# A two-layer graph network with expert layers on one core: node features in a buffer of their own, weights loaded beside the node table, and smaller tiles at three places

## The chip, the core and the metric

The kernel runs on one core of a Trainium2 chip. Its time is the device time of one execution in microseconds. Engines are named as the profile names them: PE is TensorE (PEld its weight load), DVE is VectorE, ACT is ScalarE, POOL is GpSimd, SP is SyncE; SP computes nothing here and only issues transfers.

## What is computed

There are 6,250 nodes with 256 features (x), 106,250 edges sorted by their destination node, and two layers. Each layer adds to x first a graph term, then a mixture of eight experts, each on the layer-normed x. Cut to what matters:

```python
# layer 0, graph term
msg = feat[src] * eweight                      # feat = layernorm(x), 256 wide
agg = segment_sum(msg, dst); deg = segment_sum(1, dst)
x = x + concat([agg / max(deg, 1), feat]) @ W.T + b
# layer 0, experts: 8 of 256 -> 512 -> 256, combined by the top two gate weights
h = relu(einsum('td,edh->teh', layernorm(x), W1) + b1)
x = x + einsum('ted,te->td', einsum('teh,ehd->ted', h, W2) + b2, combine)
# layer 1, graph term: h = relu(layernorm(x) @ Wp.T + bp), 128 wide
agg = sqrt(segment_sum(edge_vals * (h ** 2)[src], dst))
x = x + h @ W1.T + b1 + agg @ W2.T + b2
# layer 1, experts: 8 of 256 -> 256 -> 256 with gelu, every expert computed for every token
```

Layer 1 gathers rows of all nodes, so its first gather comes after the last node of layer 0.

## The kernel before

**Table.** In the first stage x (6.4 MB) is loaded to the chip in seven pieces, layer-normed (DVE for the statistics, ACT for the scaling), and split into a float16 value and a float16 remainder; POOL makes the remainder (L563). SP stores the halves to a table in memory (L442, `t0_store`), because gathers read rows of memory. x lies during this in the start of `wbuf`, the buffer that later holds the expert weights (`x0`). Hence SP issues the two weight loads of layer 0 (4 MB each, L475 and L476) only behind the last table store.

**Graph sums.** The edges are cut into 208 groups of 512. For each group POOL issues four indirect DMAs (L593), each of which fetches 128 rows of the table by their source index into a ring of 4 groups (layer 0) or 8 groups (layer 1). DVE builds one-hot matrices of the destinations (L1092, L1093; `onehots`), PE multiplies them with the gathered rows (L668, L670, L672 in layer 0, L676 in layer 1), and DVE adds the window of 40 nodes to the sums (L1124, L1126; `add_windows`). A ring place is free again when PE has used it.

**Tiles.** Nodes are worked in tiles of up to four blocks of 128 (49 blocks). `ENDS` gives the sizes at the front and the end of each layer; what is between is made of fours. Before, both layers have eleven tiles of 512 nodes, then 256, 256 and 128. A tile has `M` steps, 32 in layer 0 and 16 in layer 1. In step n PE makes 128 hidden features of an expert (L686, into `psH`) and multiplies earlier ones down (L717, into `psY`); ACT applies the activation (L1476, `active`), DVE scales by the gate weight (L1287), ACT rounds to float16 (L1484, `hidden_high`), DVE makes the remainder (L1293, `hidden_low`). Around the steps a tile has work of its own: linear layers (L781), transposes, layer norms, gates.

**Order of the work.** Every engine's program is written out step by step. The groups of tile 0 are summed in a prologue ahead of the first step; those of a tile t > 0 are laid by `place` and `plan` into the last steps of tile t-2 (from step `turn`) and the first of tile t-1, in proportion to step lengths. For t = 1 there are four places in the prologue (`begun`), each with weight `LEAD`. In layer 0 this gives 19 groups for tile 0 and 7 more that are begun ahead of the first step; 26 groups stand before it. Layer 1 has 19 and 16.

The prologue of a layer also prepares the weights, at the groups of tile 0 that the `at_` lists name: the largest magnitude of each of four pieces (`magnitudes`, DVE, L980), then `scales` (which also makes the bias rows `b2` and only then signals `scales_ready`), then each of 16 matrices in turn in two halves: ACT makes the high one (L1489, `matrix_high`), DVE the low one (L1034, `matrix_low`). The parts are written over the raw weights with one slot of distance, and so the high part of matrix k waits for the low part of k-1:

```python
def matrix_high(l, k):
    wait(act, l.w_lo, k)
    f(l.part(k, 0), l.raw(k), ACT.Copy, scale=...).then_inc(l.w_hi, 1)
```

The float32 weights of layer 1 are loaded by SP once layer 0 has used its hidden features for the last time (`hid_used`), ahead of the last tile's results.

## Time and profile before

| | |
|---|---|
| median of 3 runs | 3165.16 us (3151.24 to 3171.52) |
| the profiled execution | 3155.42 us; its span 3153.5 us |
| PE, PEld busy | 2363.2 us, 1403.0 us |
| DVE busy | 1814.1 us |
| POOL busy | 1685.7 us, of it 1656.0 in 1,664 indirect DMAs |
| ACT busy | 1132.0 us |
| mean granted clock of PE | 0.898 of full speed |
| stages, cut at the first activation of each layer | table to 81 us, prologue 0 to 264, layer 0 to 1769, prologue 1 to 2012, layer 1 to the end |

The profiled execution is 1.9 us longer than its span. "remote" and "another core or an unknown queue" are releases for which the profile found no sender; on a single core they are late releases of its own engines or queues. "issue" is time in which an engine waited for nothing that the profile shows.

### The profile page before, as it was taken

The page shows a single profiled execution, that of the slowest core. Times are in us where ns is not written, and L with a number is a line of the kernel's source. Part 1 is how long each engine was busy: PE and PEld are TensorE (multiplying, and loading weights), DVE is VectorE, ACT ScalarE, POOL GpSimd, SP SyncE. Part 2 cuts the span into 40 slices and gives each one's busy share as a digit, 9 for nine tenths or more (in the row PEclk, how much of TensorE's full clock was granted, in tenths as well). Part 3 has the DMA queues.
Part 4 walks back from the last instruction along what each step waited for, and adds up shares of the span by engine and source line. Part 5 has one row for each costly group of instructions (what it writes and reads, how often), then busy time and mean ns, then how long its engine had stood idle before and what let it go on. Part 6 is the DMA issues. An engine that isn't in the chain of part 4 may idle for free.

```text
span 3153.5 us, 44173 instructions
## 1 busy us (share of the span) xinstructions
PE 2363.2 (75%) x16195; PEld 1403.0 (44%) x16325; DVE 1814.1 (58%) x4532; ACT 1132.0 (36%) x1835; POOL 1685.7 (53%) x1678
## 2 busy tenths in 40 slices
PE   0136989988989999899999424577777677877897
PEld 0123444544544445444568423344444444444556
DVE  8454767666767667676767323245444444544566
ACT  3022343433443434434556301133333232323356
POOL 3656555564565555644330367666666666666620
PEclk9997999999999999999999655688887888888899
DMA  6532233232332332322220212122212222122210
GB/s 217 200 90 86 81 91 90 85 94 79 93 94 82 92 91 84 101 71 81 71 59 10 97 42 58 44 55 60 62 51 53 62 60 62 50 56 60 54 31 18
DMA packets 115779, 237.82 MB, mean 75 GB/s; under 512 B 30291, under 2 KB 69453, under 8 KB 115045
## 3 DMA queue, kind: packets, MB, share of 16 engines
q0 software_dynamic: 66560, 163.68, 19.0%
q1 hardware_dynamic: 48996, 71.26, 6.6%
q8 instruction: 129, 2.11, 0.3%
q14 instruction: 94, 0.76, 0.1%
HBM read 209.16 MB, written 25.67 MB: 74 GB/s over the span
## 4 chain that ended last, share of the span: by engine, by line
PE 43%; DVE 18%; another core or an unknown queue 17%; issue 14%; ACT 5%; DMA 1%; POOL 1%; DVEq 0%; ACTq 0%; SPq 0%; POOLq 0%
PE psH L686 16%; PE psY L717 15%; PE psM L781 4%; PE psE L676 3%; DVE hsc L1293 3%; DVE hid L1287 3%; ACT hid L1476 2%; PE psE L668 2%; ACT hsc L1484 1%; DVE acc L1126 1%; DVE mag L980 1%; DVE wbuf L1034 1%; PE psE L672 1%; PE psE L670 1%
## 5 line engine op out<-in xcount | busy, mean ns | idle before, releaser
L593 POOL DMA_INDIRECT ring<-table,src_s x1664 | 1656.0, 995 | 1287.7 <-issue 609.5
L717 PE MATMUL psY<-hsc,wbuf 128*128 128x512 f16 (+2 forms) x4032 | 952.9, 367 | 280.9 <-DVE acc L1126 157.0
L686 PE MATMUL psH<-xnT,wbuf 128*128 128x512 f16 (+2 forms) x4032 | 938.2, 369 | 44.6 <-issue 32.7
L1476 ACT ACTIVATE hid<-psH,b,scl 128x512 f32<-128x512 f32 (+2 forms) x672 | 486.0, 723 | 1074.9 <-PE psH L686 521.0
L1287 DVE TENSOR_TENSOR hid<-hid,psC 128x512 f32<-128x512 f32 (+2 forms) x672 | 415.9, 619 | 590.9 <-ACT hid L1476 304.6
L717 PEld LDWEIGHTS psY<-hsc,wbuf 128*128 128x128 f16 x4032 | 390.8, 101 | 759.2 <-DVE acc L1126 197.1
L686 PEld LDWEIGHTS psH<-xnT,wbuf 128*128 128x128 f16 x4032 | 382.3, 103 | 380.4 <-issue 107.9
L1293 DVE TENSOR_TENSOR hsc<-hid,hsc 128x512 f16<-128x512 f32 (+2 forms) x672 | 416.0, 619 | 0.4 <-ACT hsc L1484 0.3
L1484 ACT ACTIVATE hsc<-hid 128x512 f16<-128x512 f32 (+2 forms) x672 | 381.4, 568 | 28.5 <-DVE hid L1287 28.1
L676 PEld LDWEIGHTS psE<-ohbuf,ring 128*128 128x128 f32 x1664 | 262.5, 230 | 59.5 <-issue 22.0
L676 PE MATMUL psE<-ohbuf,ring 128*128 128x40 f32 x1664 | 251.5, 308 | 41.7 <-DMA ring<-table,src_s 20.4
L1126 DVE TENSOR_TENSOR acc<-acc,psE 128x120 f32 (+1 forms) x416 | 98.4, 237 | 300.9 <-remote 207.0
L643 PE MATMUL psY<-ones_h 128*128 128x1 f16 x92 | 15.8, 185 | 260.2 <-DVE ohbuf L1093 119.3
L1124 DVE TENSOR_TENSOR acc<-acc,psE 128x80 f32 x208 | 48.9, 235 | 207.7 <-remote 157.2
L668 PE MATMUL psE<-ohbuf,ring 128*128 128x80 f16 x1664 | 140.9, 203 | 26.9 <-DMA ring<-table,src_s 25.8
L668 PEld LDWEIGHTS psE<-ohbuf,ring 128*128 128x128 f16 x1664 | 125.4, 103 | 44.1 <-DMA ring<-table,src_s 26.0
L670 PE MATMUL psE<-ohbuf,ring 128*128 128x40 f16 x1664 | 137.8, 189 | 0.1
L643 PEld LDWEIGHTS psY<-ones_h 128*128 128x128 f16 x92 | 11.5, 127 | 269.5 <-DVE ohbuf L1093 120.6
L670 PEld LDWEIGHTS psE<-ohbuf,ring 128*128 128x128 f16 x1664 | 118.9, 98 | 23.0 <-issue 4.9
L1489 ACT ACTIVATE wbuf<-wbuf,scl 128x1024 f16<-128x1024 f32 (+1 forms) x32 | 29.9, 935 | 252.4 <-issue 126.3
L1093 DVE TENSOR_TENSOR ohbuf<-ohbuf,wpair 128x320 f16<-128x320 f16 x208 | 102.5, 493 | 7.1
L781 PE MATMUL psM<-gnn_w,aggs 128*128 128x256 f32 x294 | 83.9, 395 | 7.8 <-DVE aggs L1148 4.6
(161 smaller groups left out, 1863.1 us busy)
## 6 DMA issues: line engine op xcount, KB each, us to landing
ring<-table,src_s POOLq DMA_INDIRECT x1664
wbuf<-w_in SPq DMA_DIRECT2D x2, 4096.0 KB, 15.7
wbuf<-x_in SPq DMA_DIRECT2D x7, 896.0 KB, 12.5
table<-ring SPq DMA_DIRECT2D x7, 896.0 KB, 3.6
feat<-table SPq DMA_DIRECT2D x11, 512.0 KB
xin<-x_in SPq DMA_DIRECT2D x11, 512.0 KB
x_d<-x SPq DMA_DIRECT2D x11, 512.0 KB
xin<-x_d SPq DMA_DIRECT2D x11, 512.0 KB
```

Of the source, the lines that this page charges most:

```text
L593: pool.indirect_dma_start(out=l.ring[:, g % l.R, k, :], out_offset=None, in_=l.table, in_offset=bass.IndirectOffsetOnAxis(ap=src_s[:, c:c ...
L668: mm(psE[:, u:u + 2 * W], hi, ohw0[:, q, k, :, :].rearrange("p c n -> p (c n)"), start=(k == 0), stop=False)
L670: mm(psE[:, u:u + W], lo, ohw0[:, q, k, 0, :], start=False, stop=(k == SUB - 1))
L676: last = mm(psE[:, o:o + W], l.ring[:, r, k, :], ohw1[:, q, k, :], start=(k == 0), stop=(k == SUB - 1))
L686: last = mm(psH[n % 2][:, 0:l.TT[t]], l.w1(e, i, k, c), x[:, j, k, 0:l.TT[t]], start=(k == 0 and m == 0), stop=(k == KD - 1 and m == 2))
L717: last = mm(psY[d][:, 0:l.TT[t]], l.w2(e, i, c, d), h[:, j, 0:l.TT[t]], start=False, stop=(n == l.M - 1 and m == 2))
L781: last = mm(psM[b][:, (s % 2) * D:(s % 2 + 1) * D], x[:, s * P:(s + 1) * P], w, start=(m == 0), stop=(m == len(parts) - 1))
L1126: tt_(v, v, ps, ALU.add).then_inc(l.window_added, 1)
L1287: tt_(h, h, psC[:, 0:l.TT[t]], ALU.mult).then_inc(l.hid_scaled, 1)
L1293: tt_(h[:, 1, 0:l.TT[t]], hid[n % 4][:, 0:l.TT[t]], h[:, 0, 0:l.TT[t]], ALU.subtract).then_inc(l.hid_lo, 1)
L1476: f(hid[n % 4][:, 0:l.TT[t]], psH[n % 2][:, 0:l.TT[t]], (ACT.Relu, ACT.Gelu)[l.i], scale=l.un_up, bias=l.b1[:, n // l.HC, n % l.HC:n % l.H ...
L1484: f(hsc[k % HS][:, 0, 0:l.TT[t]], hid[n % 4][:, 0:l.TT[t]], ACT.Copy).then_inc(l.hid_hi, 1)
```

## The change

- x gets a buffer `work` of its own. The work areas of the tiles (one-hots, `featT`, `res`, `xnT`, `hid`, ...) are laid over it, as x is dead when they begin. The weights no longer share memory with x, and ACT issues both weight loads behind piece 2 of the table stage (`WLOAD`).
- The raw weights lie two slots from the parts (`AHEAD = 2`): high part k waits for low part k-2.
- In layer 0 the magnitudes come at groups 0, 0, 0 and 1, the reduction at 3, the scales at 4 (before: 3, 4, 6, 7; 10; 10). The bias rows are a function and a semaphore of their own (`b2_ready`), at group 7 in layer 0 and 11 in layer 1.
- Layer 0 begins with tiles of 2, 2, 3 and 3 blocks and ends with 2 and 1 (15 tiles, nine of them of four blocks). Layer 1 has eight tiles of four blocks, then eight of two, and one of one (17 tiles).
- `LEAD` is 1700 instead of 1200. With the sizes this makes 11 groups for tile 0 of layer 0 and 5 more ahead of the first step: 16. Layer 1 keeps 19 and 16.
- There are three `hid` buffers instead of four.
- SP stores the last tile's results ahead of loading layer 1's weights.

```diff
-ENDS = (([], [2, 2, 1]), ([], [2, 2, 1]))
+ENDS = (([2, 2, 3, 3], [2, 1]), ([], [2] * 8 + [1]))
-LEAD = 1200
+LEAD = 1700
+HB = 3
+AHEAD = 2
+WLOAD = 2
...
-        wbuf = sb("wbuf", [P, (2 * NX + 1) * SLOT[0]])
+        wbuf = sb("wbuf", [P, (2 * NX + AHEAD) * SLOT[0]])
-        x0 = wbuf[:, 0:sh.NROW * D].rearrange("p (j d) -> p j d", d=D)
+        work = sb("work", [P, sh.NROW * D])
+        x0 = work[:, :].rearrange("p (j d) -> p j d", d=D)
...
-                self.at_mags = ((3, 4, 6, 7), (2, 3, 4, 5))[i]
-                self.at_scales = (10, 8)[i]
-                self.at_reduce = 10
+                self.at_mags = ((0, 0, 0, 1), (2, 3, 4, 5))[i]
+                self.at_scales = (4, 8)[i]
+                self.at_b2 = (7, 11)[i]
+                self.at_reduce = (3, 10)[i]
...
-            sp.dma_start(L[0].raw(0, NX), a["w1_0"]).then_inc(L[0].w1_loaded, 16)
-            sp.dma_start(L[0].raw(NX, NX), a["w2_0"]).then_inc(L[0].w2_loaded, 16)
             b2_load(L[0])
...
+                results(l.NT - 1)
                 if l.i == 0:
                     sp.wait_ge(l.hid_used, l.M * l.NT)
                     sp.dma_start(L[1].raw(0, NX), a["w1_1"]).then_inc(L[1].w1_loaded, 16)
                     sp.dma_start(L[1].raw(NX, NX), a["w2_1"]).then_inc(L[1].w2_loaded, 16)
-                results(l.NT - 1)
...
-                pe.wait_ge(l.scales_ready, 1)
+                pe.wait_ge(l.b2_ready, 1)
...
+                if i == WLOAD:
+                    act.dma_start(L[0].raw(0, NX), a["w1_0"]).then_inc(L[0].w1_loaded, 16)
+                    act.dma_start(L[0].raw(NX, NX), a["w2_0"]).then_inc(L[0].w2_loaded, 16)
...
-                wait(act, l.hid_lo, l.M * t + n - 3)
-                f(hid[n % 4][:, 0:l.TT[t]], psH[n % 2][:, 0:l.TT[t]], (ACT.Relu, ACT.Gelu)[l.i], scale=l.un_up,
+                k = l.M * t + n
+                wait(act, l.hid_lo, k - HB + 1)
+                f(hid[k % HB][:, 0:l.TT[t]], psH[n % 2][:, 0:l.TT[t]], (ACT.Relu, ACT.Gelu)[l.i], scale=l.un_up,
...
             def matrix_high(l, k):
 
-                wait(act, l.w_lo, k)
+                wait(act, l.w_lo, k - AHEAD + 1)
```

## Rows read from the trace of the kernel before

**Rows 1.** The page: its span, and the chain that ended last, by engine.

```profile
span 3153.5 us, 44173 instructions
...
PE 43%; DVE 18%; another core or an unknown queue 17%; issue 14%; ACT 5%; DMA 1%; POOL 1%; DVEq 0%; ACTq 0%; SPq 0%; POOLq 0%
```

**Rows 2.** Busy time by stage; columns PE, PEld, DVE, ACT, POOL, PEclk, DMA share, GB/s.

```profile
0.00:81.00 81.00, 0.18 (x1) 0.10 (x1) 67.75 (x198) 29.68 (x43) 29.00 (x13) 1.00 0.61 221
81.00:264.00 183.00, 50.27 (x655) 41.65 (x657) 95.73 (x196) 23.43 (x25) 112.80 (x114) 0.92 0.41 134
264.00:1769.00 1505.00, 1363.54 (x10319) 764.80 (x10393) 1009.28 (x2390) 648.98 (x1111) 725.53 (x719) 0.98 0.28 81
1769.00:2012.00 243.00, 80.98 (x390) 71.30 (x391) 68.30 (x195) 17.42 (x26) 155.31 (x161) 0.52 0.22 60
2012.00:2935.00 923.00, 679.15 (x3493) 399.27 (x3536) 439.71 (x1168) 288.41 (x411) 603.26 (x612) 0.84 0.21 56
2935.00:3154.00 219.00, 189.07 (x1339) 125.90 (x1348) 133.34 (x387) 124.09 (x222) 59.78 (x60) 0.96 0.12 34
```

**Rows 3.** Timeline of POOL, 50 to 81 us; columns start us, us, what [idle before].

```profile
59.31 3.57 POOL L563 TENSOR_TENSOR ring<-wbuf,ring 128x1792 f16<-128x1792 f32 x1 [2.65 <-ACT ring L1428]
65.54 9.27 POOL L563 TENSOR_TENSOR ring<-wbuf,ring 128x1792 f16<-128x1792 f32 x2 [2.65 <-ACT ring L1428]
80.89 1.30 POOL L593 DMA_INDIRECT ring<-table,src_s  x1 [6.08 <-issue]
```

**Rows 4.** Timeline of SP's queue, 70 to 77 us.

```profile
75.21 0.43 SPq L475 DMA_DIRECT2D wbuf<-w_in  x1
```

**Rows 5.** Busy time in two stretches of 5 us; columns as in rows 2.

```profile
55.00:60.00 5.00, 0.00 (x0) 0.00 (x0) 4.90 (x12) 3.71 (x5) 2.35 (x2) 1.00 0.45 184
...
85.00:90.00 5.00, 0.00 (x0) 0.00 (x0) 0.00 (x0) 0.00 (x0) 3.79 (x4) 1.00 0.99 419
```

**Rows 6.** The chain of waits, 74 to 130 us; columns start us, us, what.

```profile
90.02 13.22 DMA ring<-table,src_s
```

**Rows 7.** Timeline of DVE, 110 to 120 us.

```profile
112.28 4.41 DVE L980 TENSOR_REDUCE mag<-wbuf 128x1 f32<-128x4096 f32 x1
```

**Rows 8.** Timeline of POOL, 157 to 196 us.

```profile
173.78 1.95 POOL L593 DMA_INDIRECT ring<-table,src_s  x1 [3.86 <-remote]
176.03 0.94 POOL L593 DMA_INDIRECT ring<-table,src_s  x1 [0.30 <-issue]
...
192.40 1.95 POOL L593 DMA_INDIRECT ring<-table,src_s  x1 [2.79 <-remote]
```

**Rows 9.** Timelines of DVE and of ACT, 174 to 180 us.

```profile
176.13 1.28 DVE L1034 SCALAR_TENSOR_TENSOR wbuf<-wbuf,scl 128x1024 f16<-128x1024 f32 x1 [1.22 <-ACT wbuf L1489]
...
177.44 1.15 ACT L1489 ACTIVATE wbuf<-wbuf,scl 128x1024 f16<-128x1024 f32 x1 [1.35 <-DVE wbuf L1034]
```

**Rows 10.** Four tiles of layer 0 (512, 512, 256, 256 nodes), columns as in rows 2.

```profile
1276.00:1402.00 126.00, 111.62 (x830) 59.67 (x834) 83.45 (x191) 49.94 (x80) 66.64 (x68) 0.99 0.31 89
1402.00:1520.00 118.00, 111.16 (x757) 58.19 (x765) 80.99 (x182) 51.45 (x82) 55.90 (x56) 0.97 0.26 75
...
1619.00:1682.00 63.00, 57.29 (x544) 47.82 (x544) 45.03 (x135) 36.69 (x82) 7.64 (x8) 1.00 0.14 41
1682.00:1733.00 51.00, 48.68 (x452) 42.33 (x451) 34.48 (x108) 34.45 (x82) 0.00 (x0) 1.00 0.04 12
```

**Rows 11.** Tiles 6, 9, 10, 11 and 12 of layer 1, columns as in rows 2.

```profile
2627.00:2729.00 102.00, 76.75 (x393) 45.01 (x398) 49.13 (x131) 32.23 (x47) 67.46 (x68) 0.83 0.21 57
...
2935.00:3011.00 76.00, 65.29 (x346) 37.43 (x352) 44.00 (x111) 32.74 (x48) 46.97 (x47) 0.91 0.20 53
3011.00:3065.00 54.00, 52.85 (x296) 29.91 (x299) 36.16 (x96) 31.13 (x46) 12.82 (x14) 1.00 0.14 35
3065.00:3102.00 37.00, 31.21 (x264) 24.99 (x262) 24.89 (x81) 24.63 (x47) 0.00 (x0) 1.00 0.06 21
3102.00:3132.00 30.00, 24.68 (x218) 20.09 (x216) 18.52 (x65) 23.17 (x45) 0.00 (x0) 1.00 0.03 10
```

**Rows 12.** The page: the costliest groups, the one of `hidden_low`; columns busy, mean ns | idle before.

```profile
L1293 DVE TENSOR_TENSOR hsc<-hid,hsc 128x512 f16<-128x512 f32 (+2 forms) x672 | 416.0, 619 | 0.4 <-ACT hsc L1484 0.3
```

More of the change, by code:

```diff
@@ L137, in build_program, with part_of_work @@
         SLOT = (KD * HC0 * P, KD * HC1 * P)
-        wbuf = sb("wbuf", [P, (2 * NX + 1) * SLOT[0]])
+        wbuf = sb("wbuf", [P, (2 * NX + AHEAD) * SLOT[0]])
         wbuf_h = wbuf[:, :].bitcast(F16)
-        x0 = wbuf[:, 0:sh.NROW * D].rearrange("p (j d) -> p j d", d=D)
+        work = sb("work", [P, sh.NROW * D])
+        x0 = work[:, :].rearrange("p (j d) -> p j d", d=D)
+        taken = [0]
+        def part_of_work(n):
+            taken[0] += n
+            assert taken[0] <= sh.NROW * D
+            return work[:, taken[0] - n:taken[0]]
         b1_0 = sb("b1_0", [P, NX, HC0])
@@ L176, in build_program @@
         idx = sb("idx", [P, 1], I32)
-        ohbuf = sb("ohbuf", [P, 8 * SUB * W])
-        ohv = ohbuf[:, :].bitcast(F16)
+        ohbuf = part_of_work(8 * SUB * W)
+        ohv = ohbuf.bitcast(F16)
         oh0 = ohv[:, 0:4 * SUB * W].rearrange("p (r k n) -> p r k n", r=4, k=SUB)
         ohw0 = ohv[:, 4 * SUB * W:12 * SUB * W].rearrange("p (r k c n) -> p r k c n", r=4, k=SUB, c=2)
-        ohw1 = ohbuf[:, :].rearrange("p (r k n) -> p r k n", r=8, k=SUB)
+        ohw1 = ohbuf.rearrange("p (r k n) -> p r k n", r=8, k=SUB)
         acc = sb("acc", [P, 3, WACC])
@@ L189, in build_program @@
         xin = sb("xin", [P, SUB, D])
-        feat = sb("feat", [P, SUB, 2 * D], F16)
-        featT = sb("featT", [P, KD, T])
-        res = [sb(f"res{i}", [P, SUB, D]) for i in range(2)]
-        xn = sb("xn", [P, SUB, D])
-        xnT = [sb(f"xnT{i}", [P, 2, KD, T], F16) for i in range(2)]
-        hid = [sb(f"hid{i}", [P, T]) for i in range(4)]
-        hsc = [sb(f"hsc{i}", [P, 2, T], F16) for i in range(HS)]
+        featT = part_of_work(KD * T).rearrange("p (k n) -> p k n", k=KD)
+        feat = part_of_work(SUB * D).bitcast(F16).rearrange("p (s d) -> p s d", s=SUB)
+        res = [part_of_work(SUB * D).rearrange("p (s d) -> p s d", s=SUB) for _ in range(2)]
+        xn = part_of_work(SUB * D).rearrange("p (s d) -> p s d", s=SUB)
+        xnT = [part_of_work(KD * T).bitcast(F16).rearrange("p (c k n) -> p c k n", c=2, k=KD) for _ in range(2)]
+        hid = [part_of_work(T) for _ in range(HB)]
+        hsc = [part_of_work(T).bitcast(F16).rearrange("p (c n) -> p c n", c=2) for _ in range(HS)]
         yT = sb("yT", [P, KD, T])
@@ L200, in build_program @@
         hT = sb("hT", [P, T])
-        hp = sb("hp", [P, SUB, P])
+        hp = part_of_work(SUB * P).rearrange("p (s d) -> p s d", s=SUB)
         t0st = sb("t0st", [P, XR, 6])
@@ L215, in build_program @@
         m4 = sb("m4", [P, 4, SUB])
-        gt = sb("gt", [P, SUB, NX, NX])
-        eq = sb("eq", [P, SUB, NX, NX])
+        gt, eq = (part_of_work(SUB * NX * NX).rearrange("p (s e j) -> p s e j", s=SUB, e=NX) for _ in range(2))
         mask = sb("mask", [P, SUB, NX])
@@ L307, in __init__ @@
                 self.scales_ready = s("scales_ready")
+                self.b2_ready = s("b2_ready")
                 self.w_hi = s("w_hi")
@@ L391, in raw @@
             def raw(self, k, n=1):
[L393 removed]
+                return wbuf[:, (k + AHEAD) * self.slot:(k + AHEAD + n) * self.slot]
             def part(self, k, j):
@@ L1014, in scales, with biases @@
                 dve.scalar_tensor_tensor(l.wgh[:, 1, :, :], l.wg[:, :, :], l.s_wg, l.wgh[:, 0, :, :],
-                                         ALU.mult, ALU.subtract)
+                                         ALU.mult, ALU.subtract).then_inc(l.scales_ready, 1)
+            def biases(l):
                 dve.wait_ge(l.b2_loaded, 16 * CP)
@@ L1285, in scale @@
                     dve.wait_ge(l.spread_ready, NX * t + n // l.HC + 1)
-                h = hid[n % 4][:, 0:l.TT[t]]
+                h = hid[(l.M * t + n) % HB][:, 0:l.TT[t]]
                 tt_(h, h, psC[:, 0:l.TT[t]], ALU.mult).then_inc(l.hid_scaled, 1)
@@ L1292, in hidden_low @@
                 h = hsc[(l.M * t + n) % HS]
-                tt_(h[:, 1, 0:l.TT[t]], hid[n % 4][:, 0:l.TT[t]], h[:, 0, 0:l.TT[t]],
+                tt_(h[:, 1, 0:l.TT[t]], hid[(l.M * t + n) % HB][:, 0:l.TT[t]], h[:, 0, 0:l.TT[t]],
                     ALU.subtract).then_inc(l.hid_lo, 1)
@@ L1323, in _ @@
                         add_windows(l, [g - 1])
-                    if g in l.at_mags:
-                        magnitudes(l, l.at_mags.index(g))
+                    for k in range(4):
+                        if g == l.at_mags[k]:
+                            magnitudes(l, k)
                     if g == l.at_scales:
                         scales(l)
+                    if g == l.at_b2:
+                        biases(l)
                     for k in split_at(l, g):
@@ L1483, in hidden_high @@
                 wait(act, l.hid_used, k - HS + 1)
-                f(hsc[k % HS][:, 0, 0:l.TT[t]], hid[n % 4][:, 0:l.TT[t]], ACT.Copy).then_inc(l.hid_hi, 1)
+                f(hsc[k % HS][:, 0, 0:l.TT[t]], hid[k % HB][:, 0:l.TT[t]], ACT.Copy).then_inc(l.hid_hi, 1)
             def matrix_high(l, k):
-                wait(act, l.w_lo, k)
+                wait(act, l.w_lo, k - AHEAD + 1)
                 f(l.part(k, 0), l.raw(k), ACT.Copy, scale=l.s_w1 if k < NX else l.s_w2)\
```

5 lines of the change are left out of this document (2 added, 3 removed).

## Prediction

> **What bounds the kernel now.** I read the page's chain first. PE has 43% of it, DVE 18%, and late releases and "issue" together 31% [rows 1]: no single engine sets the time, so each stage must be read by itself. The busy time by stage shows four regimes [rows 2]. Up to 81 us nothing can be gathered; DVE, busy 68 of 81 us, sets the pace. From 81 to 264 us (prologue of layer 0) PE is busy only 50 of 183 us, POOL 113. In layer 0's tiles PE is busy 1364 of 1505 us: PE bounds them. In layer 1, up to 2935 us, PE has 679 of 923 and POOL 603; both look free, but a POOL instruction of 0.95 us is followed by 0.30 us of issue [rows 8], so 612 gathers take 612 x 1.25 = 765 us. The reader should see there that only layer 0's tiles are full, and that half a per cent of the span is 16 us: each part below must be sized to a few microseconds.
>
> Prologue 0 goes by groups. POOL waits for a ring place at 173.78 and at 192.40 us, and between them lie three groups: 18.6 / 3 = 6.2 us for each [rows 8], though the 4 gathers of a group are issued in 5.0. First data are there at 90.02 + 13.22 = 103.2 us [rows 6]. With 26 groups ahead of the first step this gives 103 + 26 x 6.2 = 264, the stage's end [rows 2]. In layer 1 a full tile takes 102 us with 68 gathers, 17 groups: 6.0 us each [rows 11], the same pace. So I take the supply of groups, not PE, as what bounds both.
>
> **Start of layer 0 (A).** Two things change: data come at another time, and 16 groups stand before the first step instead of 26.
>
> The weights (8 MB) leave SP's place at 75.21 us [rows 4] and go out from ACT behind piece 2 of the table. With a piece each 6.2 us, from 59.31 to 65.54 [rows 3] that is near 47 us. The transfer engines are 0.45 busy there against 0.99 at 85 to 90 us, at 419 GB/s [rows 5], so 8.4 MB need 20 us of full engines, some 36 us beside the rest: they land near 89 us. Their cost is on the table's own pieces and stores. The first gather stands at 80.89 us [rows 3], behind the last store. I take it 8 us later, at 89 (0 if the stores pass freely, 20 if they wait for all the weights). What is saved: the first gathers then need not share with the weights. They took 13.22 us to land [rows 6]. With 8 gathers issued for 10 us before the last of them, as now, and a landing of a few us, the first sum comes near 97 instead of 103: -6 us net (from -14 to +14).
>
> Ten groups fewer: 10 x 6.2 = -62. The weights' work must not become the longer path. Four magnitudes of 4.41 us [rows 7] are 18 us on DVE, from about 80 to 103 us, in time in which DVE has nothing else (it is idle at 85 to 90 us [rows 5]). Scales follow at group 4. Then 16 matrices: now DVE works 1.28 us and waits 1.22 for ACT, ACT works 1.15 and waits 1.35 [rows 9], 2.5 us a matrix and 40 us in all; with two slots of distance they overlap and take at least 16 x 1.28 = 20. From 107 us both end (127 or 147) lie ahead of the last group (97 + 16 x 6.2 = 196). So the shorter splitting is hidden mostly; the part of it that stands at the front of tile 0 behind the sums I put at -3. First activation at 193 instead of 264: A = -71 us (bounds -85 and -45).
>
> **The ten groups come back (B).** They are summed beside the tiles now. A 512-node tile with 68 gathers takes 126 us, one with 56 takes 118 [rows 10]: 8 us for three to four groups of sums, 2.0 to 2.7 us each. Ten give +20 (to +27); I take the lower end, since the row of 118 has also the later tile's wait in it.
>
> **Small tiles in layer 0 (C).** Without its sums (17 x 2.0) a 512-node tile is 126 - 34 = 92 us. The 256-node tiles take 63 and 51 us [rows 10], 55 and 49 without theirs. Two 256 for one 512 cost 104 - 92 = +12; a 384 between them is about 73. The first ten blocks: 55 + 49 + 73 + 73 = 250, against 2.5 x 92 = 230: +20. At the end one 256-node tile is gone, its blocks in larger ones: -9. C = +11 (0 to +20).
>
> **Supply of the first tiles (D).** Tiles 0 to 3 are to sum 54 groups (10, 12, 16, 16 in the written order). At 6.2 us that is 335 us; they take 250 + 54 x 2.0 = 358. The cover is 23 us thin, and the ring holds only 4 groups. I put +8 on it (0 to +15). Next late is POOL.
>
> **What costs nothing.** Three `hid` buffers: DVE's low part follows its scaling with 0.4 us of idle in 672 cases [rows 12], so the buffer that ACT waits for is already free a step earlier; if that failed, ACT's 1.3 us per step would show. Bias rows later: PE needs them only at its first linear layer. SP's results ahead of layer 1's weights: one transfer moves by a few us in a stage of 243 us in which the transfer engines are 0.22 busy [rows 2]; the hp store and the last results come no later, E = -3 (0 to -6). The prologue of layer 1 has the same 35 groups; its splitting overlaps, hidden behind the groups as in A.
>
> **256-node tiles in layer 1 (F).** Tiles 6 to 10 (17 and later 10 groups) took from 2627 to 3065 us, 438 us [rows 11]. They become one 512-node tile with 10 groups in it, one 256 after it, and six 256 with 51 groups together. The first is the tile that took 76 us; the second lies between 54 and 76, taken 62 [rows 11]. For a 256-node tile with 8.5 groups no row exists. From below: 8.5 x 5.0 = 42.5 us of POOL's issue. From above: the 256-node tiles at the end take 37 and 30 us with hardly a sum [rows 11]; with 8.5 groups at (102 - 54) / 17 = 2.8 us, the difference of full and empty 512-node tiles, they are 30 + 24 = 54 to 37 + 24 = 61. Group pace: 8.5 x 6.0 = 51. I take 51, since 102 us for 17 groups holds for all full tiles. Sum 76 + 62 + 6 x 51 = 444: F = +6 (-33 to +54). What the fours ended with, 37, 30 and 22 us, stays.
>
> **Sum.** -71 + 20 + 11 + 8 - 3 + 6 = -29 us against the profiled 3155.4, so 3126. That run is 10 us below the median of 3165.2; from the median the sum gives 3136.
>
> One rule speaks against loading the weights beside the table. The Trainium skill, page "DMA: Bandwidth & Descriptors", section "Queues, rings and completion order", says that each transfer engine takes turns between the queue rows that it has work for, a packet at a time. The section "Issuing engines are not separate DMA queues" adds that transfers started by ACT, SP or POOL run on the same 16 engines. By it the table stores share with the weights and the gathers start later, but do not wait for all 8 MB; that is the 8 us above rather than 20. The trace agrees in kind: the gathers beside the weights took 13.22 us and still landed before all the weights could have.
>
> **The rivals.**
> R1, slower: layer 1's 256-node tiles are bound by the chain PE, ACT, DVE, ACT, DVE, PE inside each step, which has the same number of hand-overs for half the columns, with the gathers' sums put in between. For it: the 37 and 30 us without sums are more than half of 54, and releases come late while POOL issues (the 17% of [rows 1], the 3.86 and 2.79 us of [rows 8]). Against it: 17 groups at 6.0 us explain the full tiles without it. With 61 us instead of 51, and its 256-node forerunner too, F is +60: 3165 - 29 + 54 = 3190. It decides from 56 us a tile: 6 x 5 = 30 eats the whole gain.
> R2, faster: the pace of 6.0 us in layer 1 isn't POOL's but the step's, and smaller tiles free the ring sooner: 45 us a tile (POOL's 42.5 and its waits). 6 x 6 = -36: 3100.
> R3, the start does not come: the weights hold the last stores for all of 20 us, or the splitting is the longer path, and the first activation stands at 215 or later. -71 becomes -49: 3136 + 22 = 3158.
> R4: PE's clock. In prologue 1 the granted clock is 0.52, in layer 1's tiles 0.80 to 0.84 and in layer 0's 0.98 [rows 2, 11]. If it went to its lower level in the 256-node tiles, their PE time (at least 52.85 / 2 us at full clock [rows 11], with sums near 38) would be twice that, some 18 us more per tile: +110, 3250. Against it: the 37 and 30 us tiles had 1.00.
>
> **How the numbers follow.** Forecast 0.38, R1 0.22, R2 0.22, R3 0.15, R4 0.03. The forecast's own range, by the bounds of A to D, is 3110 to 3165. To leave out at most 2 in 10 the range must reach R2 with its width below and most of R1 above: 3075 to 3205. A measurement of this kernel tells about 1% (three runs lay 0.6% apart), so faster is below 3133.5 and slower above 3196.8. Faster: R2 whole and just over half of the forecast's 0.38: 0.43. Slower: R4, a half of R1: 0.15. Within: the rest, 0.42.
>
> **What the changed profile would show.** A: first gather near 89 us and first activation near 193; wrong if the last table store lands after 100, or if DVE waits for ACT between matrices. B, C: tiles 0 and 1 of layer 0 near 75 us, tiles 2 and 3 near 105, full tiles still 126. D: POOL never waiting in the first four tiles, PE waiting for gathers. F: eight 256-node tiles of 51 us with POOL waiting little; R1 shows as 56 us or more with PE idle behind DVE and ACT while POOL waits for ring places; R2 as 45 us. The forecast fails most easily by F: one us per tile there is 6 us.

## The result and the profile after: 0.8% slower

| | before | changed |
|---|---|---|
| median of 10 runs | 3165.31 us (3151.24 to 3171.8) | 3190.54 us (3176.83 to 3197.58) |
| ratio | | 1.0077, 95% interval 1.0055 to 1.0100 |
| the profiled execution | 3155.42 us | 3199.29 us |

The change costs some 24 us where I had forecast a gain of 29. The two profiled executions are 44 us apart, since one lay near the low end of its kernel's runs and the other above the high end of its own; sums of stages below are made between traces, and what an edit is worth is taken from ratios.

The page of the changed kernel, with the rows that answer to [rows 1]:

```profile
span 3196.6 us, 46944 instructions
...
PE 45%; DVE 19%; another core or an unknown queue 17%; issue 12%; ACT 5%; DMA 1%; DVEq 0%; POOL 0%; ACTq 0%; SPq 0%; POOLq 0%
```

The shares stand within 2 points of where they stood. So this view doesn't say where the 44 us are; the stages do. Busy time by stage of the changed kernel, columns as in [rows 2]; rows three to six are the four small first tiles of layer 0, the seventh holds the tiles behind them but the last:

```profile
0.00:89.00 89.00, 0.19 (x1) 0.10 (x1) 71.55 (x197) 29.46 (x43) 27.07 (x12) 1.00 0.74 284
89.00:210.00 121.00, 29.43 (x403) 24.79 (x403) 71.36 (x147) 21.86 (x24) 77.40 (x77) 0.93 0.32 92
210.00:282.00 72.00, 59.21 (x594) 47.94 (x595) 46.33 (x140) 32.00 (x73) 35.42 (x37) 0.91 0.28 78
282.00:376.00 94.00, 72.49 (x712) 57.34 (x711) 56.97 (x165) 35.15 (x81) 47.58 (x49) 0.88 0.30 82
376.00:489.00 113.00, 95.65 (x799) 59.95 (x798) 69.62 (x180) 42.16 (x80) 62.44 (x64) 0.91 0.31 89
489.00:606.00 117.00, 96.04 (x811) 60.48 (x810) 73.82 (x187) 43.03 (x80) 63.84 (x66) 0.94 0.31 89
606.00:1765.00 1159.00, 1057.46 (x7624) 576.42 (x7685) 771.09 (x1787) 489.89 (x799) 543.59 (x543) 0.98 0.27 78
1801.00:2051.00 250.00, 81.84 (x392) 71.88 (x392) 68.43 (x195) 17.30 (x26) 164.92 (x169) 0.52 0.24 68
```

The first activation of layer 0 is at 210 us, 53 earlier than in [rows 2]. Layer 0's tiles then take from 210 to 1801 us, 1591 against 1505: 86 longer, where I had allowed 39. The first ten blocks take 396 us where the old tiles took 320 (two and a half tiles, 264 to 584). In those 396 us PE is busy 323 and idle 73; in the old 320 it was busy 282 and idle 38. So of the 76 us that these blocks lost, PE is busy in 41 and stands still in 35. Not all of the 41 is more work. The runs e5 and e6 below make the same products at a granted clock of 0.99 to 1.00, and PE is busy 286 us there for the small tiles and 265 for the old ones: 21 us are work. The other 20 are products that take longer beside all the gathers: 37 us longer in the small tiles, where the granted clock is 0.88 to 0.94, and 17 in the old ones, where it is 0.92, 0.99 and 1.00.

The start, from three timelines of the changed kernel (POOL, then ACT, then DVE):

```profile
68.90 3.58 POOL L574 TENSOR_TENSOR ring<-work,ring 128x1792 f16<-128x1792 f32 x1 [12.76 <-ACT ring L1444]
75.28 7.44 POOL L574 TENSOR_TENSOR ring<-work,ring 128x1792 f16<-128x1792 f32 x2 [2.81 <-ACT ring L1444]
89.39 1.30 POOL L604 DMA_INDIRECT ring<-table,src_s  x1 [6.67 <-issue]
...
110.97 0.40 POOL L621 PARTITION_ALL_REDUCE magr<-mag  x1 [6.39 <-issue]
```

```profile
67.12 1.70 ACT L1444 ACTIVATE ring<-work 128x1792 f16<-128x1792 f32 x1 [10.64 <-DMA table<-ring]
```

```profile
85.45 13.06 DVE L991 TENSOR_REDUCE mag<-wbuf 128x1 f32<-128x4096 f32 x3
101.01 0.24 DVE L1137 TENSOR_TENSOR acc<-acc,psE 128x80 f32 x1 [1.74 <-remote]
101.48 4.41 DVE L991 TENSOR_REDUCE mag<-wbuf 128x1 f32<-128x4096 f32 x1
```

ACT waits 10.64 us for a table store that shares the transfer engines with the weights, and the first gather goes out at 89.39 instead of 80.89 us [rows 3]. The weights had landed by 72 us, earlier than the 89 that I had worked out, so the table's pieces paid for them all at once. PE begins its first sum at 96.3 us, 5 earlier than before, but the magnitudes stand on DVE ahead of adding it (13.06 us, then 4.41): 101.01 us, where the kernel before had 102.4. POOL, which must reduce them ahead of group 3's gathers, stands still for 6.39 us at 105 to 111 us. It stood for 5.88 us ahead of its reduction in the kernel before too, at 138 to 144 us; new is only the place. The fourth group is added at 122.12 us, 1.7 later than before.

Two of layer 1's 256-node tiles, columns as above:

```profile
2792.00:2844.00 52.00, 41.06 (x300) 32.71 (x300) 29.49 (x99) 24.66 (x46) 31.65 (x33) 0.85 0.22 58
2844.00:2895.00 51.00, 39.36 (x299) 30.73 (x297) 26.69 (x92) 23.37 (x46) 30.48 (x32) 0.90 0.22 56
```

The six in the middle take 52, 51, 58, 50, 55 and 52 us, 53 on average, where I had 51.

### The profile page after: what moved, and what is told of

It reads as the page before. It is cut to its first block, busy times and chain, and to the rows that moved or that the text cites. A ratio compares the mean times of both kernels' runs of the same rounds, so it can differ in the third digit from the quotient of the medians.

```text
span 3196.6 us, 46944 instructions
## 1 busy us (share of the span) xinstructions
PE 2407.5 (75%) x17212; PEld 1517.8 (47%) x17313; DVE 1847.3 (58%) x4817; ACT 1197.7 (37%) x2053; POOL 1672.9 (52%) x1678
## 4 chain that ended last, share of the span: by engine, by line
PE 45%; DVE 19%; another core or an unknown queue 17%; issue 12%; ACT 5%; DMA 1%; DVEq 0%; POOL 0%; ACTq 0%; SPq 0%; POOLq 0%
PE psH L697 16%; PE psY L728 15%; PE psM L792 4%; PE psE L687 3%; DVE work L1306 3%; DVE work L1300 3%; ACT work L1496 2%; PE psE L679 1%; DVE acc L1139 1%; ACT work L1504 1%; PE psE L683 1%; DVE mag L991 1%; PE psC L704 1%; DVE wbuf L1047 1%
## 5 line engine op out<-in xcount | busy, mean ns | idle before, releaser
L728 PE MATMUL psY<-work,wbuf 128*128 128x512 f16 (+3 forms) x4512 | 975.1, 350 | 218.6 <-DVE acc L1139 113.1
L697 PE MATMUL psH<-work,wbuf 128*128 128x512 f16 (+3 forms) x4512 | 966.5, 352 | 59.9 <-issue 40.8
L1496 ACT ACTIVATE work<-psH,b,scl 128x512 f32<-128x512 f32 (+3 forms) x752 | 513.9, 684 | 1093.2 <-PE psH L697 516.4
L1300 DVE TENSOR_TENSOR work<-work,psC 128x512 f32<-128x512 f32 (+3 forms) x752 | 428.1, 569 | 673.9 <-ACT work L1496 329.0
L728 PEld LDWEIGHTS psY<-work,wbuf 128*128 128x128 f16 x4512 | 443.3, 102 | 650.8 <-DVE acc L1139 144.8
L697 PEld LDWEIGHTS psH<-work,wbuf 128*128 128x128 f16 x4512 | 437.2, 105 | 374.4 <-issue 106.2
L1306 DVE TENSOR_TENSOR work<-work 128x512 f16<-128x512 f32 (+3 forms) x752 | 428.1, 569 | 0.5 <-ACT work L1504 0.3
L1504 ACT ACTIVATE work<-work 128x512 f16<-128x512 f32 (+3 forms) x752 | 397.1, 528 | 48.4 <-DVE work L1300 37.5
L687 PEld LDWEIGHTS psE<-work,ring 128*128 128x128 f32 x1664 | 260.9, 231 | 52.9 <-issue 24.5
L687 PE MATMUL psE<-work,ring 128*128 128x40 f32 x1664 | 253.9, 309 | 40.5 <-issue 24.1
L1106 DVE TENSOR_TENSOR work<-work,wpair 128x320 f16<-128x320 f16 x208 | 102.4, 492 | 7.1
```

The source lines that it names most:

```text
L687: last = mm(psE[:, o:o + W], l.ring[:, r, k, :], ohw1[:, q, k, :], start=(k == 0), stop=(k == SUB - 1))
L697: last = mm(psH[n % 2][:, 0:l.TT[t]], l.w1(e, i, k, c), x[:, j, k, 0:l.TT[t]], start=(k == 0 and m == 0), stop=(k == KD - 1 and m == 2))
L728: last = mm(psY[d][:, 0:l.TT[t]], l.w2(e, i, c, d), h[:, j, 0:l.TT[t]], start=False, stop=(n == l.M - 1 and m == 2))
L1300: tt_(h, h, psC[:, 0:l.TT[t]], ALU.mult).then_inc(l.hid_scaled, 1)
L1306: tt_(h[:, 1, 0:l.TT[t]], hid[(l.M * t + n) % HB][:, 0:l.TT[t]], h[:, 0, 0:l.TT[t]], ALU.subtract).then_inc(l.hid_lo, 1)
L1496: f(hid[k % HB][:, 0:l.TT[t]], psH[n % 2][:, 0:l.TT[t]], (ACT.Relu, ACT.Gelu)[l.i], scale=l.un_up, bias=l.b1[:, n // l.HC, n % l.HC:n % l. ...
```

## Experiments

The kernel before takes 3126 to 3170 us on the different chips that were used, so each kernel is compared by its ratio to the kernel before on the same chip.

**Which part costs: e1, e2, e3.** Each is the changed kernel with sizes put back.

```diff
-ENDS = (([2, 2, 3, 3], [2, 1]), ([], [2] * 8 + [1]))
-LEAD = 1700
+ENDS = (([], [2, 2, 1]), ([], [2, 2, 1]))        # e1, LEAD = 1200
+ENDS = (([], [2, 2, 1]), ([], [2] * 8 + [1]))    # e2, LEAD = 1200
+ENDS = (([2, 2, 3, 3], [2, 1]), ([], [2, 2, 1])) # e3, LEAD = 1700
```

> The changed kernel with the tile sizes of before in both layers and the old weight of the four prologue places (1200): only the buffers, the early weight load, the pipelined splitting, the earlier magnitudes and scales, the separate bias rows, three hid buffers and SP's order are left. Theory A (the loss lies in layer 0's small first tiles, whose groups of sums cost more than the prologue's): the first activation of layer 0 stands where it stood, 264 us or up to 12 us earlier, and all behind it is as before: 3150 to 3165 us. Theory B (the early weights or three hid buffers slow the kernel and the tile sizes are innocent): 3180 us or more.

> The changed kernel with only layer 0's tile sizes (and the weight 1200) put back; layer 1 keeps its eight 256-node tiles. Theory A: near the kernel with all old sizes, 3150 to 3170 us, since the six middle 256-node tiles took 53 us each in the changed kernel's profile, 2 us over the 51 of the forecast. Theory C (layer 1's tiles carry the loss as well): 3175 us or more.

> The changed kernel with only layer 1's tile sizes put back. Theory A: 3180 to 3190 us, that is the changed kernel's time less 0 to 10 us. Theory C: 3165 us or less, the loss is gone.

Measured: e1 1.0019 (1.0000 to 1.0039), e2 1.0037 (1.0018 to 1.0057), e3 1.0067 (1.0041 to 1.0092). Layer 0's sizes (with their `LEAD`) cost e3 less e1, 0.48% or 15 us. Layer 1's cost e2 less e1, 0.18% or 6 us, within the width of both intervals. What is left, the start, costs 0.19% or 6 us. Theory A holds for the sizes; but e1 is no faster than before, and its first activation came at 273.9 us (e2: 274.8), 10 later than before and not up to 12 earlier.

**The start: e4 and e7.** e4 is the changed kernel with the weight loads back on SP; e7 has all old sizes, the loads on SP, and magnitudes, reduction and scales at their old groups.

```diff
-                if i == WLOAD:
-                    act.dma_start(L[0].raw(0, NX), a["w1_0"])...
+            sp.dma_start(L[0].raw(0, NX), a["w1_0"])...   # behind the last t0_store
 # e7 also:
+                self.at_mags = ((3, 4, 6, 7), (2, 3, 4, 5))[i]; at_scales 10; at_reduce 10; at_b2 13
```

> The changed kernel with the two weight loads of layer 0 back on SP behind the last table store; sizes as changed. The first gather goes back from 89 to 81 us, but the magnitudes, at groups 0, 0, 0 and 1, then wait on DVE for weights that land near 105 us. If the early load is worth something: 10 to 20 us over the changed kernel, 3200 to 3210. If the 8 us that the table loses are all that matters: 3182.

> All old tile sizes, the weights back on SP behind the last store, magnitudes, reduction and scales back at their old groups; left are the buffers, the pipelined splitting, the separate bias rows (group 13), three hid buffers and SP's order. If the 10 us that the first experiment's first activation came later are the early weights' hold on the table stores: 263 us or a little earlier, and 5 to 10 us below that experiment, within 0.2% of the kernel before. If they come from the buffers or from three hid: no different from the first experiment.

Measured: e4 1.0067 (1.0042 to 1.0093), no different from the changed kernel: its gathers began at 81.3 us, and its magnitudes then waited for weights, first activation 211.9. e7 0.9981 (0.9962 to 1.0001), against e1's 1.0019. Its first activation is at 254.6 us, 19 earlier than e1's and 9 earlier than before. But e10 below, which has the same instructions up to there, has it at 261.6 us, so one trace tells this place only to some 7 us. By the two, the pipelined splitting and the bias rows apart are worth 2 to 9 us, and the early weights with the early magnitudes take 12 to 19 back. In e7's trace the splitting runs at the pace that I had worked out, two matrices in 2.48 us, against 2.5 for one in [rows 9]:

```profile
157.19 2.48 DVE L1049 SCALAR_TENSOR_TENSOR wbuf<-wbuf,scl 128x1024 f16<-128x1024 f32 x2
```

**Other sizes at the front: e8.** e7 with `ENDS[0] = ([3, 3], [2, 1])`.

> As the run before it, but layer 0 begins with two 384-node tiles instead of ending with a second 256-node one (3, 3, ten of four, 2, 1; 14 tiles as before); 15 and 6 groups ahead of the first step instead of 26. By the changed kernel's profile a 384-node tile with 16 groups takes 113 to 117 us, 24 above its 73 of own work and sums where a 512-node tile has none to spare: first activation 25 to 30 us earlier, given back in the two tiles, within 0.3% of the run before it. If the early groups were worth their 6.2 us each, as I forecast: 15 us faster.

Measured: 1.0009 (0.9993 to 1.0024). The first activation came 20 us earlier (235.1), the two 384-node tiles took 109 and 117 us, and at six blocks e8 stood at 461 us, where e7 had six blocks at some 446. So the five groups taken out of the prologue were given back with more in the tiles, and the 15 us of gain that the forecast's prices gave did not come.

**What a group costs beside a tile: e5, e6.** One gather a group instead of four; PE multiplies the same 128 rows four times. Three quarters of the gathered rows, and so of the sums, are left out.

```diff
-                for k in range(SUB):
+                for k in range(1):
...
-    pe.wait_ge(l.gathered[g % l.R], 16 * SUB * (g // l.R + 1))
+    pe.wait_ge(l.gathered[g % l.R], 16 * (g // l.R + 1))
```

> The changed kernel with one gather of 128 rows per group instead of four in both layers; PE multiplies the same rows four times, so PE's and DVE's work is unchanged and three quarters of the gathered data, and so of POOL's issuing, are left out. Theory H (while POOL issues gathers, the hand-overs between PE, ACT and DVE come late, and in a small tile no long matmuls cover it): tile 1 of layer 0 falls from 94 to 75 us or less, tiles 0 to 3 together from 396 to 345 or less, layer 1's 256-node tiles from 53 to 40 or less, PE's idle time in tiles 0 to 3 from 72 to under 35 us. Theory G (the sums themselves are what a small tile can't hide: one psE, PE to DVE and back): tiles 0 to 3 stay above 380 us.

> The same thinning in the kernel with all old tile sizes (the first experiment). Theory H: full 512-node tiles of layer 0 fall by less than the small ones, from 126 to about 115 us, since PE is busy 111 to 115 of them; layer 1's from 102 to 80 (PE busy 77); and the small sizes of the run beside it then win or tie as a whole. Theory G: 126 and 102 stay, and the small sizes lose the same 25 us.

Measured: 0.7921 (0.7894 to 0.7948) and 0.7786 (0.7760 to 0.7813). Theory H held at each of its marks in e5 and went further than I had put it in e6. The page and tiles of e5 (tiles 0, 1, 2, 3 and 8 of layer 0, columns as above):

```profile
PE 62%; DVE 25%; issue 6%; ACT 4%; DMA 2%; POOL 1%; DVEq 0%; ACTq 0%; SPq 0%; POOLq 0%
```

```profile
174.00:230.00 56.00, 53.03 (x602) 46.46 (x600) 44.80 (x137) 32.42 (x73) 9.20 (x10) 0.99 0.13 39
230.00:297.00 67.00, 62.12 (x713) 53.32 (x712) 56.29 (x166) 36.01 (x81) 12.53 (x12) 0.99 0.15 45
297.00:382.00 85.00, 83.11 (x792) 56.27 (x790) 67.78 (x177) 41.97 (x80) 15.58 (x16) 0.99 0.14 43
382.00:474.00 92.00, 87.86 (x821) 59.03 (x820) 74.04 (x190) 44.14 (x81) 15.76 (x17) 1.00 0.15 46
910.00:1020.00 110.00, 109.64 (x846) 60.36 (x845) 84.34 (x197) 51.05 (x81) 17.04 (x17) 1.00 0.13 41
```

The 17% of "another core or an unknown queue" are gone from the chain, and PE is busy 286 of 300 us in the first four tiles. With the same sums to make, a 512-node tile of layer 0 takes 109.5 us instead of 126, one of layer 1 66 instead of 102, and the 26 groups of prologue 0 are done, and the first activation stands, at 197 us (e6) instead of 274 (e1). The small first tiles cost 299 - 266 = 33 us here (266 is e6's first two and a half tiles), close to the 40 that I had as B and C. With all gathers they cost 76. So the gathers take 96 us (396 - 300) from the small tiles and 54 (320 - 266) from the old ones.

One part of theory H failed: the small sizes did not win or tie. e5 is 42 us slower than e6. By the two traces 4 of these come in layer 0: the ten groups out of the prologue save only 23 us there (197.2 to 174.1), and the small tiles cost 33. The other 37 come in layer 1, where a full tile falls to 66 us with few gathers and a 256-node tile only to 39. So the small sizes have a price of their own, and what the gathers do to them is told by the stages and not by the whole time.

**Bytes or issuing: e9.** Layer 0's gathers fetch 256 bytes an index instead of 1,024 (the index now counts pieces of 256 bytes, so they come from the first quarter of the table); PE multiplies the same 128 columns four times, so three quarters of each row's columns are left out.

```diff
-    out=l.ring[:, g % l.R, k, :], ..., in_=l.table,
+    out=l.ring[:, g % l.R, k, 0:P], ..., in_=l.table.rearrange("r (a d) -> (r a) d", d=P),
```

> The changed kernel; layer 0's gathers keep their number (832) but fetch 256 bytes of each row instead of 1,024 (PE then multiplies the same 128 columns in place of four different ones), so three quarters of layer 0's gathered bytes are left out and POOL's issuing is whole. Theory P (POOL's issuing of gathers is what delays the others): layer 0's tiles stay, 71, 94, 113, 117 and about 126 us, the first activation near 210. Theory T (the traffic does it): they go towards the 56, 67, 85, 92 and 109 us, and the 174 us, of the run with a quarter of the gathers.

Measured: 1.0164 (1.0143 to 1.0184), no faster at all; it is even 0.9% above the changed kernel's ratio, which stays unexplained (full tiles of layer 0 128 us, where that has 126). Its tile 1, against 94 us in the changed kernel:

```profile
281.00:375.00 94.00, 72.98 (x710) 58.77 (x711) 56.73 (x165) 35.27 (x80) 47.39 (x49) 0.87 0.14 32
```

Half the DMA share, the same 94 us. It is not the bytes that cost, so it is something that goes by the number of gathers: their issue by POOL, or a part of each transfer that doesn't depend on its size.

**Supply or issuing: e13.** In layer 0 POOL issues its gathers without waiting for PE, into ring places that nobody reads, and PE sums one gathered block over and over (so the sums of layer 0 are those of one block).

```diff
+    if l.i == 0:
+        for k in range(SUB):
+            c = g * SUB + k
+            if c >= l.R: pool.wait_ge(l.gathered[c % l.R], 16 * (c // l.R))
+            pool.indirect_dma_start(out=l.ring[:, 1 + c % 12 // SUB, c % SUB, :], ...)
...
-    pe.wait_ge(l.gathered[g % l.R], 16 * SUB * (g // l.R + 1))
+    if g == 0: pe.wait_ge(l.gathered[0], 16)          # layer 0
-    hi, lo = (l.ring[:, r, k, ...] ...)
+    hi, lo = (l.ring[:, 0, 0, ...] ...)
```

> The changed kernel; in layer 0 POOL issues all its 832 gathers without waiting for PE, into ring places that nobody reads, and PE sums one gathered block over and over and waits for no gather. So PE, ACT and DVE are coupled to POOL by nothing, while POOL issues from 89 to about 1,130 us at 1.25 us each. Theory D (issuing delays the others' hand-overs by itself): tiles 0 to 3 stay long, 370 us or more in all against 300 with a quarter of the gathers, full tiles take 120 us or more up to the end of the gathers and 109.5 behind it. Theory S (the supply of groups through a ring of four is what costs): tiles 0 to 3 take 300 to 315 us, full tiles 109.5 throughout, prologue to the first activation 174 to 180.

Measured in one run: 3987.58 us against 3160.93, 1.26. No wait for POOL of layer 0 is left in PE, ACT or DVE behind the one reduction of the magnitudes at 111 us, and they nearly stop while POOL issues. Stretches of e13, during the gathers and behind them (tile 1, a full tile), then PE and POOL in detail:

```profile
150.00:714.00 564.00, 23.69 (x206) 17.09 (x206) 28.72 (x72) 8.30 (x12) 435.41 (x420) 0.65 0.34 99
714.00:1300.00 586.00, 89.23 (x593) 53.77 (x594) 45.97 (x139) 32.70 (x73) 401.35 (x371) 0.53 0.29 85
1300.00:1367.00 67.00, 62.24 (x713) 53.43 (x711) 55.44 (x164) 35.74 (x81) 0.00 (x0) 0.98 0.07 21
1761.00:1871.00 110.00, 109.08 (x839) 60.34 (x845) 84.32 (x197) 50.82 (x80) 0.00 (x0) 1.00 0.07 20
```

```profile
1222.22 0.37 PE L712 MATMUL psH<-work,wbuf 128*128 128x256 f16 x1 [2.42 <-issue]
1225.02 0.37 PE L712 MATMUL psH<-work,wbuf 128*128 128x256 f16 x1 [2.43 <-issue]
1227.82 0.37 PE L712 MATMUL psH<-work,wbuf 128*128 128x256 f16 x1 [2.43 <-issue]
```

```profile
1230.92 1.09 POOL L604 DMA_INDIRECT ring<-table,src_s  x1 [0.30 <-issue]
1232.32 1.09 POOL L604 DMA_INDIRECT ring<-table,src_s  x1 [0.30 <-issue]
```

PE, whose step needs no gather, starts one matmul of 0.37 us each 2.80 us there and idles 2.43 in between for nothing that the profile shows; POOL issues a gather each 1.40 us at that time, so there is one matmul to two gathers. With the weight loads, which stand between the matmuls at 1.40 us from each, it is one PE instruction to a gather. PE isn't held at this pace all the time. Of the 210 matmuls from 714 to 1236 us, 68 start 2.80 us behind the one before, 110 follow at PE's full pace in short bursts, and nine waits of 14 to 38 us make up 250 us. Theory D is right, and stronger than I had put it: tile 0 ends at 1300, behind the gathers tile 1 takes 67 us and full tiles 109.5, as in e5.

The stop outlasts the issuing. The last gather of layer 0 is the one at 1232.32, and its last packet ends at 1235.9 us. PE keeps its slow pace up to 1246, and ACT and DVE begin again only at 1260 to 1261:

```profile
1243.22 0.37 PE L743 MATMUL psY<-work,wbuf 128*128 128x256 f16 x1 [1.73 <-issue]
1246.02 0.37 PE L743 MATMUL psY<-work,wbuf 128*128 128x256 f16 x1 [2.43 <-issue]
```

```profile
1260.80 0.56 ACT L1511 ACTIVATE work<-psH,b,scl 128x256 f32<-128x256 f32 x1 [67.09 <-remote]
```

This activation waits for a sum of PE that ended at 1198.1 us (counted by steps; what it waits for of DVE had ended before). So it began 63 us late, and in the last 25 of these POOL issued nothing and no packet of a gather was under way; in tile 1 such an activation begins 0 to 1.5 us behind PE. The delay is something that the gathers leave behind them, like a backlog, and not only POOL's issuing at that moment. This rests on one execution.

**Pauses behind each gather: e10, e11, e14, e16, and the change with them: e12, e15.** e7 with a memset of a scratch tile on POOL behind gathers.

```diff
+                    if npad[0]: pool.wait_ge(s_pad, npad[0])
+                    pool.memset(pad[:, 0:n], 0.0).then_inc(s_pad, 1); npad[0] += 1
```

e10: n = 256 in layer 0 from group 26 on. e11: 256 everywhere. e14: 512 in layer 0 from group 26 on, 256 elsewhere. e16: 512 in all of layer 0, 384 in layer 1. e12 and e15 are the changed kernel with 256 everywhere, and with 512 in layer 0 from group 16 on and 256 elsewhere.

> The seventh experiment's kernel (old sizes, late weights) with a small memset on POOL behind every gather of layer 0 from group 26 on, so that POOL no longer issues them back to back. If unbroken runs of gathers are what delays the hand-overs: full tiles of layer 0 fall from 124 towards 115 us, 30 to 90 us in all. If each gather has its price wherever it stands: no change, 0 to 5 us; if POOL then becomes the bound (68 x (1.25 + 0.5) = 119 us a tile): no change or up to 20 us slower.

> The tenth experiment's kernel with the memset behind every gather of both layers, prologues included (1,664 instead of 728). A gather then stands every 1.45 us. If the delay of back-to-back gathers holds in the prologues and in layer 1 as well: the first activation of layer 0 moves from 255 to 262 us down to 240 to 250, layer 1's full tiles from 102 to 95 to 99 us; 40 to 80 us below the tenth experiment. If layer 1 and the prologues are bound by POOL's own rate (4 x 1.45 = 5.8 us a group against 6.0 to 6.2): no change within 20 us.

> The changed kernel (all its parts) with the same memset behind every gather. If the delay is what made the small tiles lose: it comes within 15 us of the run beside it, and tiles 0 to 3 of layer 0 together fall from 396 to 370 or less. If the small tiles lose for another reason: 25 to 35 us slower than the run beside it, tiles 0 to 3 at 385 or more.

> The eleventh experiment's kernel with a memset twice as long behind the gathers of layer 0 from group 26 on, a gather every 1.7 us there: 68 x 1.7 = 116 us a tile. If longer pauses take away more of the delay: full tiles of layer 0 fall from 122 to 117 us, 30 to 50 us in all. If POOL becomes the bound: same or up to 30 us slower.

> The changed kernel with the longer memset (0.54 us) behind layer 0's gathers from group 16 on and the short one elsewhere; a gather every 1.7 us beside layer 0's tiles. Since unbroken issuing stops the other engines, the pauses should free the small tiles as they freed the full ones: tiles 0 to 3 of layer 0 together near POOL's 54 x 4 x 1.7 = 367 us instead of 396, full tiles 117, and the kernel level with the fourteenth experiment's (0.962 of the kernel before) plus the 8 us that the table's stores lose and 10 to 20 for the small tiles: 0.966 to 0.972. If it stays above 0.980, the small tiles lose by something else than POOL's issuing.

> The fourteenth experiment's kernel with the long memset also in layer 0's prologue and a memset of 384 columns (some 0.43 us) in layer 1. If pauses are what every stage lacks: prologue 0 falls from 256 to 240 or less and layer 1's full tiles from 100 towards 95; 30 to 60 us faster than the fourteenth. If POOL is the bound there (26 groups x 6.8 = 177 us, 103 + 177 = 280; layer 1's tile 68 x 1.55 = 105): up to 60 us slower.

| | gather each, layer 0 / 1 | ratio (95%) | full tile, layer 0 | full tile, layer 1 | first activation | tiles 0 to 3 |
|---|---|---|---|---|---|---|
| e7 | 1.25 / 1.25 us | 0.9981 (0.9962 to 1.0001) | 123.8 us | 101.8 us | 254.6 us | |
| e10 | 1.45 / 1.25 | 0.9802 (0.9780 to 0.9823) | 121.4 | 102.3 | 261.6 | |
| e11 | 1.45 / 1.45 | 0.9762 (0.9733 to 0.9792) | 122.1 | 99.8 | 259.5 | |
| e14 | 1.65 / 1.45 | 0.9619 (0.9582 to 0.9657) | 117.0 | 103.3 | 255.6 | |
| e16 | 1.65 / 1.55 | 0.9842 (0.9813 to 0.9870) | 116.9 | 108.2 | 273.6 | |
| changed | 1.25 / 1.25 | 1.0077 (1.0055 to 1.0100) | 126.2 | 102.5 | 210.4 | 396 us |
| e12 | 1.45 / 1.45 | 0.9882 (0.9847 to 0.9917) | 121.1 | 102.2 | 209.3 | 392 |
| e15 | 1.65 / 1.45 | 0.9687 (0.9657 to 0.9716) | 117.7 | 102.3 | 207.9 | 360 |

The full tiles are means of those with 17 groups behind the first ones. In layer 1 single ones scatter with the short pauses (81 to 118 us in e14), and the mean stays.

Three views of e14: POOL's timeline in layer 0, its waits over the whole run (what for, us in all, times, longest), and a full tile (columns as above).

```profile
901.09 0.95 POOL L608 DMA_INDIRECT ring<-table,src_s  x1 [0.17 <-issue]
902.04 0.54 POOL L614 MEMSET pad<- 128x512 f32 x1
902.75 0.95 POOL L608 DMA_INDIRECT ring<-table,src_s  x1 [0.16 <-issue]
```

```profile
POOL ring L608 <- PE psE L691: 52.2, 17, 18.7
...
POOL ring L608 <- remote: 1.3, 1, 1.3
```

```profile
846.00:963.00 117.00, 110.89 (x837) 60.48 (x843) 87.33 (x195) 50.92 (x81) 105.34 (x137) 0.99 0.33 95
```

POOL's waits in the changed kernel:

```profile
POOL ring L604 <- PE psE L683: 349.7, 76, 18.8
POOL ring L604 <- remote: 305.5, 134, 6.0
```

POOL used to run into a full ring and stand still (e7: 352 us of waits for PE and 282 marked "remote"); with 0.7 us behind each gather, where 0.3 stood, it hardly waits, a tile takes what POOL needs (68 x 1.7 = 116 us, some memsets being longer than 0.54), and PE has 111 of it. That the others moved mainly in POOL's waits before, and now move in the pauses, is my reading; no run tests it by itself. The short pauses moved little at the small tiles: e12 has 392 us there and is 1.2% above e11, so of its two expectations the one came true by which the small tiles lose for another reason. Of the 45 us between the two traces, 25 stand in front of layer 0's last tile and 21 in layer 1. The longer pauses moved much (e15: 360, where I had 367; ratio 0.969, where I had 0.966 to 0.972), which speaks for the gathers again. The 0.7% that is left from e14 to e15 may be the price of the small sizes of their own, which e5 and e6 show; no run divides it further. The prologue and layer 1 gain nothing from more: e16's full tiles of layer 1 rise to 108 us, POOL's own 68 x 1.55 = 105, and its prologue to 274. Only the gap between the layers got shorter with the short pauses (from 272 to 275 us in e7 and e10, counted from the last tile's first activation, to 253 in e11 and e14). Of the 81 us between the traces of e7 and e14, layer 0's tiles make 69 and this gap 19, while layer 1 loses 7. e14 beats both kernels: 3.8% faster than before, 3.6% faster than e7. With its pauses the change is still behind, 0.9687 to 0.9619.

## Why the prediction was wrong, point by point

**The failed step is how the ten groups come back (B) and with what cover (D).** The prediction said 2.0 us for each group beside a tile and 8 us for the supply of the first tiles, from two full tiles of [rows 10]. A group's sums cost PE, ACT and DVE about 1.1 us each (e5: (109.5 - 96.2) / 12, tiles with 17 and with 5 groups). The rest is what the group's four gathers take from the other engines. In a 512-node tile with 17 groups it is (126 - 109.5) / 17 = 1.0 us a group, together my 2.0; in the small first tiles it is 96 / 54 = 1.8, and 2.9 with the sums. My price was right for the tiles that I took it from and wrong for the tiles that I applied it to. e5 and e13 show that the gathers do it and e9 that their bytes don't; its place in the changed kernel are PE's 73 idle us and the 37 us by which it is busy longer than in e5. In all, layer 0's sizes were to give -62 + 20 + 11 + 8 = -23 us and gave +15 by the ratios of e3 and e1.

**Ten groups out of the prologue, -62:** held. Between e1 and the changed kernel, which differ in the sizes alone up to there, the first activation moves from 273.9 to 210.4, 63.5 us. But I read the 6.2 us as the price of supply. In e6 the same 26 groups end 77 us sooner than in e1: 3 us a group, and with few gathers the ten groups save 23 us and not 62. So at least about half of the 6.2 us is the same delay, and it went along into the tiles.

**The start, -12 with the front's 3 us and E's 3:** failed, +6 (e1). The first gather came at 89.39 us, where I had it. PE's first sum came 5 us earlier, near the forecast's 97, but the magnitudes, which I had placed in DVE's idle time, stood ahead of adding it, and by the fourth group the lead was gone. The splitting, which I had as hidden, is worth 2 to 9 us by e10 and e7. E's 3 us can't be told: the gap between the layers scatters between 272 and 290 us among the traces with all gathers and no pauses. Rival R3 had named the stores held by the weights; this part of it came true.

**Small tiles (C), +11:** near. B and C for the first ten blocks were +40, and with few gathers they cost 33.

**Layer 1 (F), +6:** held, +6 by e2 and e1 (not clear of the intervals), 53 us a tile. R2's 45 us did not come either. The level at which R1 decides, 56, wasn't reached on average. R4 did not come: the granted clock of the two tiles shown is 0.85 and 0.90. The bounds that I gave for F, -33 to +54, don't follow from my own 42.5 and 61 us a tile, which make -45 and +66; R1's time is then at least 3196 and not 3190. That R1's 3190 is the time measured is luck, since it puts the loss into layer 1. But its mechanism, late hand-overs between the engines while POOL gathers, is the one that decided; I had weighed it for layer 1, at 0.22, and not for layer 0's first tiles, two of which have the same size and all of which have more steps. I also argued against it by the pace of 6.0 us a group, taking that for POOL's supply. e6 shows that it isn't: with the same sums such a tile takes 66 us, 3.9 a group.

**What costs nothing:** three `hid` buffers and SP's order stand in e7, which is as fast as the kernel before or a little faster.

**The share of the weights with the stores:** held. The first gather came 8.5 us later, not the 20 of waiting for all the weights. This agrees in kind with the rule of the Trainium skill that the prediction took from its page "DMA: Bandwidth & Descriptors", section "Queues, rings and completion order". The row of 13.22 us that I gave for the same was a weak one: in the kernel before the last packet of the weights ended at 101.1 us, and that gather landed at 103.2.

**What the profile had shown.** The 17% of releases by nobody [rows 1] and POOL's waits marked "remote" [rows 8] were on the page. I used them for one rival; a cause without a name was in a sixth of the chain, and I priced each step as if it were a constant of the step.

What in the gathers delays the others stays open. e9 rules out the gathered bytes, and e13 shows that PE then stands with no wait for POOL, at times at one matmul for two gathers, and that the delay goes on for some 25 us behind the last gather. No run here shows which resource they share, and none tells POOL's issue of a gather apart from the part of its transfer that doesn't go by bytes: every run that thinned out or spaced the one did so with the other.

## What to carry to other kernels

When the chain has a large share that no engine owns, find out with one run what it hangs on (thin out the suspected instruction and keep the rest) before pricing anything. A price per item read beside large tiles doesn't hold beside small ones: what is hidden there is bare here. Where one engine issues indirect gathers in unbroken rows, try pauses on that engine ahead of moving work about: here they gave 3.6% (e14 against e7), and the change of sizes cost 0.5% in layer 0.
